# Output projection's low terms last, one more down block among the transposed scores, prefix sums in the routing, one register load a unit

**Profile.** The page is one execution under the profiler, slowest core; times in us unless marked ns, Lnnn a source line. Parts: engine busy times, 40 slices in busy tenths (PEclk is TensorE's granted clock), DMA queues, the critical chain, the costliest instruction groups (busy, mean ns, idle before and its releaser), DMA issues.

```text
span 2340.7 us, 54857 instructions
## 1 busy us (share of the span) xinstructions
PE 2265.2 (97%) x15488; PEld 1829.7 (78%) x15489; DVE 1676.0 (72%) x4896; ACT 1203.1 (51%) x2204; POOL 1418.7 (61%) x2357
## 2 busy tenths in 40 slices
PE   7799999999999999999999999999999999997997
PEld 6577788887888878788887788878788887776775
DVE  5877777777777777777777777777777777744664
ACT  2455554545555555554545555555554545544654
POOL 3456665556665566665556665566665556652766
PEclk7899999999999999999999999999999999998999
DMA  6334455445444444455455534444455445433552
GB/s 171 56 79 98 93 106 109 103 106 109 106 88 96 95 95 95 93 107 109 103 106 109 106 88 96 95 95 95 93 106 109 103 106 109 97 70 129 191 186 96
DMA packets 153805, 246.03 MB, mean 105 GB/s; under 512 B 36258, under 2 KB 96034, under 8 KB 153762
## 3 DMA queue, kind: packets, MB, share of 16 engines
q1 hardware_dynamic: 141092, 211.96, 42.8%
q0 software_dynamic: 12672, 33.58, 4.1%
HBM read 58.76 MB, written 52.43 MB: 48 GB/s over the span
## 4 chain that ended last, share of the span: by engine, by line
PE 83%; DVE 5%; issue 5%; ACT 3%; POOL 2%; DMA 1%; SPq 1%; DVEq 0%; POOLq 0%; ACTq 0%
PE ffn_bank L1329 23%; PE ffn_bank L1481 17%; PE score_bank L1432 9%; PE score_bank L1498 8%; PE mix_bank L1517 8%; PE mix_bank L1329 4%; PE score_bank L1329 3%; PE score_bank L1362 2%; PE ffn_bank L1689 2%; ACT probs L736 1%; PE mix_bank L1441 1%; PE score_bank L1689 1%; DVE cn_l L991 1%; PE mix_bank L1388 1%; DVE nT_l L991 1%
## 5 line engine op out<-in xcount | busy, mean ns | idle before, releaser
L736 ACT ACTIVATE probs<-score_bank 128x512 f32<-128x512 f32 (+1 forms) x1024 | 480.1, 555 | 183.0 <-PE score_bank L1498 182.9
L612 POOL TENSOR_SCALAR_AFFINE_SELECT probs<-probs 128x256 f32<-128x256 f32 x1280 | 567.3, 485 | 10.3 <-ACT probs L736 10.1
L1481 PE MATMUL ffn_bank<-w,hidden 128*128 128x256 f32 x2048 | 501.3, 381 | 0.0
L1481 PEld LDWEIGHTS ffn_bank<-w,hidden 128*128 128x128 f32 x2048 | 365.4, 190 | 39.9
L1088 DVE TENSOR_REDUCE row_max<-score_bank 128x2 f32<-128x256 f32 x1024 | 381.9, 414 | 0.0
L1081 DVE COPY_PREDICATED score_bank<-wraps_half,score_bank 128x128 f32<-128x128 uint32 x1024 | 250.3, 290 | 141.8 <-PE score_bank L1432 135.7
L721 ACT ACTIVATE hidden<-ffn_bank,b_col 128x512 f32<-128x512 f32 x256 | 176.2, 688 | 324.5 <-PE ffn_bank L1329 324.5
L1025 DVE COPY_PREDICATED probs<-wraps,v_ones 128x256 f32<-128x256 uint32 x512 | 284.0, 619 | 80.0 <-ACT probs L736 79.6
L1432 PE MATMUL score_bank<-k_stack,q_pad 96*128 96x192 f32 (+2 forms) x2048 | 322.7, 288 | 13.7 <-DVE row_max L1088 10.4
L1432 PEld LDWEIGHTS score_bank<-k_stack,q_pad 96*128 96x128 f32 x2048 | 297.5, 196 | 45.0 <-DVE row_max L1088 8.5
L1498 PE MATMUL score_bank<-q_pad,k_stack 98*128 98x512 f32 (+1 forms) x1024 | 317.8, 411 | 0.7 <-ACT probs L736 0.5
(11 more groups left out here) (200 smaller groups left out, 4010.2 us busy)
## 6 DMA issues: line engine op xcount, KB each, us to landing
q_pad<-q_h SPq DMA_DIRECT2D x512, 128.0 KB, 2.4
k_stack<-k_h SPq DMA_DIRECT2D x512, 64.0 KB, 2.0
q_pad<-q_l SPq DMA_DIRECT2D x256, 128.0 KB, 2.4
attended<-shape_constants SPq DMA_DIRECT2D x32, 544.0 KB, 10.1
x_in<-in_L_attn_x SPq DMA_DIRECT2D x32, 512.0 KB
k_stack<-k_l SPq DMA_DIRECT2D x256, 64.0 KB, 2.0
hidden<-attended SPq DMA_DIRECT2D x18, 512.0 KB, 4.0
ctxT<-attended SPq DMA_DIRECT2D x8, 512.0 KB, 4.1
```

The source lines that it names most:

```text
L612: done = nc.gpsimd.affine_select(out=block[:, s], in_=block[:, s], compare_op=ALU.is_ge, fill=0.0, base=0 if sign == 1 else WINDOW - P, pa ...
L736: nc.scalar.activation(probs[:, p % 4, 4 * P * kc:4 * P * kc + n], score_bank[kc][:, 0:n], ACT.Exp, scale=SCALE).then_inc(exp_done, 1)
L1481: last = mm(bank[:, D * (t % 2):D * (t % 2) + D], hidden[:, m, P * t:P * t + P], w2[:, m, :], start=m == 0, stop=m == NM - 1)
```

**Starting point.**

| what | value |
|---|---|
| time, median of 3 runs | 2343.99 us (2343.24 to 2345.04) |
| time of the profiled execution, and its span | 2342.44 us, 2340.7 us |
| TensorE (PE) busy | 2265.2 us, 97% |
| VectorE (DVE) / ScalarE (ACT) / GpSimd (POOL) busy | 72% / 51% / 61% |
| share of TensorE in the chain that ended last | 83% |
| mean granted clock of TensorE | 0.983 |
| one iteration, from a first matmul of `project_out` to the next (1003.06 to 1066.90) | 63.84 us |
| first iteration, the 28 matmuls of `route_ranks` (from 48.70) | 4.32 us and 1.85 us busy |
| last stage, two steps between the transposes of successive units (2164.85, 2170.51, 2175.71) | 5.66 us, 5.20 us |

**Task.**

```python
def attention_block(x):                      # on layernorm(x0); its output is added to x0
    h = layer_norm(x, ln1_w, ln1_b)
    q, k, v = h @ Wq + bq, h @ Wk + bk, h @ Wv + bv
    attn = softmax(q k^T / 4 + bias)         # bias: NEG_INF where j > i or i - j > 128
    x = x + (attn v) @ Wo + bo
    h2 = layer_norm(x, ln2_w, ln2_b)
    return x + gelu(h2 @ W1 + b1) @ W2 + b2

def tile_block(x):                           # on layernorm(x1); its output is added to x1
    idx = argmax(position_code @ sign(tile_sigs).T)      # 512 positions, 8 experts
    return x @ W[idx].T + b[idx]
```

**Modification.** It touches four places. In `project_out` all terms that read the high part of the context come first, for all four row tiles, and the terms with its low part last. In the steady iteration one down block moves behind the first transposed scores, and each block after it moves one place on; `down(c, 1, 3)` comes behind the input transposes of the first half and the first half of `scores_T(b, 3)`. The routing's ranks are made from sums over the one-hot rows, five more operations on VectorE and three matmuls in place of 28; the second half of the hidden bias moves behind the first transposed scores, and two small loads leave the first group. In the last stage one instruction reads the four expert numbers of a unit.

```diff
-            for i, v in enumerate((ln1_w, ln1_b, ln2_w, ln2_b)):
+            for i, v in enumerate((ln1_w, ln1_b)):
...
+            for i, v in enumerate((ln2_w, ln2_b)):
+                sp.dma_start(ln_col[:, 2 + i, :], col(v, KD), allow_slow_non_contiguous=True).then_inc(loaded, 16)
...
-                nc.vector.tensor_tensor(r_onehot, r_cand, spread(r_small[:, 1, :]), ALU.is_equal).then_inc(route_dve, 1)
+                link(nc.vector.tensor_tensor(r_onehot, r_cand, spread(r_small[:, 1, :]), ALU.is_equal))
+                nc.vector.memset(r_cand[:, 0, :], 0.0)
+                link(nc.vector.tensor_copy(r_cand[:, 1, :], r_onehot[:, 0, :]))
+                link(nc.vector.tensor_tensor(r_cand[:, 2, :], r_cand[:, 1, :], r_onehot[:, 1, :], ALU.add))
+                link(nc.vector.tensor_tensor(r_cand[:, 3, :], r_cand[:, 2, :], r_onehot[:, 2, :], ALU.add))
+                nc.vector.tensor_tensor(r_groups, r_cand[:, 3, :], r_onehot[:, 3, :], ALU.add).then_inc(route_dve, 1)
...
-                for c in range(NT):
-                    for c2 in range(c + 1):
-                        mm(ffn_bank[0][:, NE * c:NE * c + NE], const("before") if c2 == c else const("ones"),
-                           r_onehot[:, c2, :], start=c2 == 0, stop=c2 == c)
-                for c in range(NT):
-                    last = mm(ffn_bank[0][:, NE * NT:NE * NT + NE], const("ones"), r_onehot[:, c, :], start=c == 0,
-                              stop=c == NT - 1)
-                last.then_inc(route_mm, 1)
+                ranks = ffn_bank[0][:, 0:NE * NT]
+                mm(ranks, const("before"), r_onehot.rearrange("p c e -> p (c e)"), start=True, stop=False)
+                mm(ranks, const("ones"), r_cand.rearrange("p c e -> p (c e)"), start=False, stop=True)
+                mm(ffn_bank[0][:, NE * NT:NE * NT + NE], const("ones"), r_groups, start=True, stop=True).then_inc(route_mm, 1)
...
-            def project_out(c, u):
+            def project_out(c):
+
                 until(pe, cTh_done, c, KD)
-                for s in range(2):
-                    cols = slice(P * (2 * u + s), P * (2 * u + s) + P)
-                    last = split_product(score_bank[2 + u][:, D * s:D * s + D], [
-                        (cn_h[:, k, cols], cn_l[:, k, cols], wo_h[:, k, :], wo_l[:, k, :]) for k in range(KD)],
-                        rows=True, low=lambda: until(pe, cTl_done, c, KD))
-                last.then_inc(attn_ready, 1)
+                for low in range(2):
+                    if low:
+                        until(pe, cTl_done, c, KD)
+                    for t in range(NT):
+                        out_t = score_bank[2 + t // 2][:, D * (t % 2):D * (t % 2) + D]
+                        cols = slice(P * t, P * t + P)
+                        terms = [(cn_l[:, k, cols], wo_h[:, k, :]) for k in range(KD)] if low else \
+                            [(cn_h[:, k, cols], w[:, k, :]) for w in (wo_h, wo_l) for k in range(KD)]
+                        for i, (lhsT, rhs) in enumerate(terms):
+                            last = mm(out_t, lhsT, rhs, start=not low and i == 0 and t % 2 == 0,
+                                      stop=bool(low) and i == KD - 1 and t % 2 == 1,
+                                      skip_group_check=True)
+                        if low and t % 2:
+                            last.then_inc(attn_ready, 1)
...
-                    for i in range(2, 4):
-                        down(c, i // 4, i % 4)
+                    down(c, 0, 2)
...
                     scores_T(b, 0, (0, 1))
                     if c is not None:
-                        down(c, 1, 0)
+                        down(c, 0, 3)
                     scores_T(b, 0, (2, 3))
                     max_transposes(b, 1)
+                    if c is None:
+                        hidden_bias(1)
+                    if c is not None:
+                        down(c, 1, 0)
+                    scores_T(b, 1)
                     if c is not None:
                         down(c, 1, 1)
-                    scores_T(b, 1)
+                    scores_T(b, 2)
                     if c is not None:
                         down(c, 1, 2)
-                    scores_T(b, 2)
-                    if c is not None:
-                        down(c, 1, 3)
                     if ahead:
                         input_transposes(b + 1, c, (0,))
                     scores_T(b, 3, (0, 1))
+                    if c is not None:
+                        down(c, 1, 3)
                     context(b, 0, 0)
...
+                _, experts = nc.values_load_multi_w_load_instructions(
+                    unit_expert[0:1, bass.ds(n * RUN, RUN)], engines=[mybir.EngineType.PE], min_val=0, max_val=NE - 1)
...
                 for j in range(RUN):
-                    e = pe.value_load(unit_expert[0:1, bass.ds(n * RUN + j, 1)], min_val=0, max_val=NE - 1)
+                    e = experts[j]
```

More of the change, by code:

```diff
@@ L201, in build @@
         b1_mm = sem("b1_mm")
+        b1_done = sem("b1_done")
         route_mm = sem("route_mm")
@@ L364, in col @@
             return v.rearrange("(m p) -> p m", p=P)
-        NFIRST, NLOAD = 12, 8
+        NFIRST, NLOAD = 10, 10
         x_rows = x.rearrange("b (t p) d -> b p t d", p=P)
@@ L916, in output_bias, with hidden_bias @@
                 nc.vector.tensor_tensor(bo_row[:, :], mix_bank[0][:, 0:D], bo_row[:, :], ALU.add).then_inc(bo_done, 1)
-            def hidden_bias():
-                dve.wait_ge(b1_mm, 2)
-                link(nc.vector.tensor_tensor(b1_col[:, :], mix_bank[1][:, 0:NM], b1_col[:, :], ALU.add))
+            def hidden_bias(part):
+                dve.wait_ge(b1_mm, part + 1)
+                cols = slice(NM // 2 * part, NM // 2 * (part + 1))
+                nc.vector.tensor_tensor(b1_col[:, cols], (mix_bank, ffn_bank)[part][1][:, cols], b1_col[:, cols], ALU.add)\
+                    .then_inc(b1_done, 1)
             def route_choice():
@@ L932, in route_choice @@
                 link(nc.vector.tensor_reduce(r_small[:, 1, :], r_cand, AX_X, ALU.max))
-                nc.vector.tensor_tensor(r_onehot, r_cand, spread(r_small[:, 1, :]), ALU.is_equal).then_inc(route_dve, 1)
+                link(nc.vector.tensor_tensor(r_onehot, r_cand, spread(r_small[:, 1, :]), ALU.is_equal))
[4 more added lines that the diff above has]
+                nc.vector.tensor_tensor(r_groups, r_cand[:, 3, :], r_onehot[:, 3, :], ALU.add).then_inc(route_dve, 1)
+                dve.wait_ge(route_dve, 1)
             def route_starts():
@@ L1026, in last_masks @@
                 last.then_inc(last_ready, 1)
-                if isinstance(b, int) and b == 0 and p > 0:
-                    route_expert(p)
+                if isinstance(b, int) and b == 0 and 1 <= p <= NE // 2:
+                    for e in range(2 * p - 1, min(2 * p + 1, NE)):
+                        route_expert(e)
             def q_lo(b, g):
@@ L1161, in iteration @@
                             if c is None:
-                                hidden_bias()
+                                hidden_bias(0)
                         if ahead and STATS_FROM <= h < STATS_FROM + NT:
@@ L1285, in hidden_bias @@
                     for k in range(KD):
-                        last = mm(mix_bank[1][:, m:m + 1], w1_raw[:, k, P * m:P * m + P], ln_col[:, 3, k:k + 1],
+                        last = mm((mix_bank, ffn_bank)[part][1][:, m:m + 1], w1_raw[:, k, P * m:P * m + P], ln_col[:, 3, k:k + 1],
                                   start=k == 0, stop=k == KD - 1)
@@ L1355, in input_transposes @@
                         until(pe, qkl_done, 0, 6)
+                        pe.wait_ge(b1_done, 2)
                 transpose_rows(normed, input_bank, nT_ready, ks)
@@ L1555, in iteration @@
                 if c is not None:
-                    project_out(c, 0)
-                    project_out(c, 1)
+                    project_out(c)
                 if c is None:
@@ L1588, in iteration @@
                         max_transposes(b, 0)
-                    if c is None and m == 1:
-                        hidden_bias(1)
                     if c is None and m == 2:
@@ L1649, in iteration @@
                 else:
-                    for i in range(4, 8):
+                    for i in range(3, 8):
                         down(c, i // 4, i % 4)
```

**Outcome.** Slower: a run takes 1.6% more time than it did.

| what | before | after |
|---|---|---|
| time, median of 6 runs each | 2344.01 us | 2381.27 us |
| ratio of the times, 95% interval | | 1.0159 (1.0146 to 1.0172) |
| span of the profiled execution | 2340.7 us | 2378.8 us |
| start to VectorE's first sum behind the projection | 110.0 us | 107.6 us |
| a steady iteration, from that sum to the next one's (median of 31) | 63.83 us | 65.10 us |

The change costs 37 us. Nearly all of it lies in the steady iterations: 1.27 us in each, where the 31 stretches from one sum to the next together grew by 37.5 us. The start got 2.4 us shorter and the last stage 3.0 us longer; together that is the 38.1 us by which the span of the profiled execution grew.

The account below looks back on a forecast made before the run. TensorE, busy 97% of the span, was taken as the bound, with chains through VectorE deciding. 2344 + 15 + 21 - 10 - 4 = 2366 us; as some waits may overlap, the forecast was 2364 us, range 2330 to 2382.

Parts of the forecast that it names:

- The output projection delays the first pair of row tiles: Steady iterations: first two row tiles ready 0.5 us later, swallowing the quarter microsecond gained; times 31, 15 us lost.
- The last down block comes later: Steady iterations: block about 1.1 us later, 0.40 us slack; TensorE waits 0.7 us more for low input part, 21 us lost.
- The earlier transposed scores gain little: Steady iterations: the earlier exponentials gain little, as the last heads' maxima are not ready sooner; no size in the sum.
- The last stage gains 10 us by fewer register reads: Last stage: groups start 1.13 us apart, an estimated 0.07 us of it reading registers; times 136 groups, 10 us gained.
- The shorter ranks save 4 us at the start: First iteration: the shorter ranks save about 4 us.
- The strongest way to the other side: Neither chain later for TensorE, 8 us kept, register reads twice as dear (20 us), with ranks 2312 us; faster: 0.22.

**Why the prediction was right about the direction and wrong about the last stage.**

The forecast was 2364 us (2330 to 2382, slower with 0.72), and 2381.27 us was measured: inside the range, near its upper end. The main cause is the order of work on TensorE in the steady iterations, 1.27 us in each. With both moves of that order undone, and the rest of the change kept, the kernel took 2343.54 us, as before.

- *The output projection delays the first pair of row tiles, and the row transposes wait for it: 0.5 us an iteration, the saved wait for the low part swallowed.* Right, in mechanism and size. The instruction behind the row transposes starts 0.55 us later, counted from the projection's first matmul, and with the old projection alone an iteration took 0.54 us less. A version with the low terms last in each pair of tiles, first pair early, took 0.53 us less, so it is the lateness that costs. That version does without the wait for the low part and gains nothing by it.
- *The last down block comes later, VectorE does its sum, the masks and the input parts after it in its own order, and TensorE waits 0.7 us more for the low part.* Right in mechanism, too large: the wait grew from 0.28 to 0.56 us, and moving that block alone back made an iteration 0.30 us shorter. The arrival of TensorE at this wait was taken as unchanged; the wait at the first transposed scores (next point) had already made it later.
- *The earlier transposed scores gain little, as the maxima of the last heads are not ready sooner.* This stopped half way. If TensorE comes one block (0.68 us) sooner to something that is not ready, it waits: the row maxima end at 1049.56 and TensorE starts at 1049.61, 1.19 us behind the block's first matmul instead of 0.68 us. With the last block back in its place, an iteration is still 0.39 us longer than with all down blocks back. Both down terms together came to 0.69 us, by chance the 0.7 us that was put on one.
- *The last stage gains 10 us by fewer register reads.* This is the step that failed. The stage took 3.0 us more (205.8 us against 202.7 us). The saving inside the units came, and larger than estimated: the groups start about 0.98 us apart instead of 1.13 us (for example 2192.35 and 2193.34 in the changed kernel), 0.15 us less where 0.07 us had been put on a register read, and from the first to the last group of all units it is 98.2 us instead of 116.6 us. The prediction multiplied that saving by all groups and put the one read that takes the place of four at nothing. From a unit's transposes to its first product it is now 46.8 us in all instead of 30.3 us: in 16 units about 2 us instead of about 1 us. These are the 16 units where TensorE has just been waiting for the normalised rows of its transposes, so that little work lies ahead of the read to hide it. Another 3.8 us went between a unit's last group and the next transposes. That it is the read of the four registers is concluded from the trace and the program, and not tested. Four output buffers instead of two took away VectorE's waits for the scatters (40.4 us) and left the stage at 206.9 us, so these were not the limit.
- *The shorter ranks save 4 us at the start.* 2.4 us came. TensorE is through with the ranks in 1.2 us instead of 5.9 us (six matmuls in the trace instead of 28; in the program three calls instead of 14), but just ahead of them it now waits 2.28 us for row maxima, which VectorE makes behind its routing sums; which of the edits at the start gives how much was not tried apart.

In sum: 37.5 us lost in the steady iterations where 36 us were forecast, 3 us lost in the last stage where 10 us gained were forecast, and 2.4 us gained at the start instead of 4 us. Of the miss of 17 us, 13 us are the last stage. The strongest way to the other side, that neither chain gets later for TensorE, did not happen: both did.

**What to carry to other kernels.**

Where an in-order engine is busy for 97% of the span, ask of every moved block two things: who waits for its result, and is what the engine now meets sooner ready by then? Here two producers came later (the first pair of row tiles by 0.5 us, the last down block) and one consumer came one block (0.68 us) earlier, and that cost 0.54, 0.30 and 0.39 us an iteration, with not one matmul added there. And when small costs are gathered into one, ask what stands ahead of it: in the last stage four reads spread over a unit became one at its head; 18.4 us were saved inside the units, and 16.5 us were lost at their heads.

**What the runs showed of the hardware that was not expected.**

Single iterations are about 2 or 5 us longer in four of the variants: two of 31 with the old projection, two with the low terms last by pair, three with only the last down block back, 19 with four row buffers. The profiled executions of the kernel before, of the changed kernel and of those with all down blocks back had none, the first iteration left aside, which is 0.5 to 1.5 us longer. Each of these 26 iterations has one such stretched pair of masks as below (3.1 us, or 4.0 us with only the last down block back), and no other iteration of any trace has one. One of the longer ones, with the old projection, in the timelines of VectorE, GpSimd and TensorE:

```profile
858.55 3.12 DVE L1036 COPY_PREDICATED probs<-wraps,v_ones 128x256 f32<-128x256 uint32 x2
```
```profile
854.87 7.79 POOL L615 TENSOR_SCALAR_AFFINE_SELECT probs<-probs 128x256 f32<-128x256 f32 x20
```
```profile
861.72 0.86 PE L1527 MATMUL mix_bank<-probs,v_ones 128*32 128x256 f32 x16 [1.44 <-DVE probs L1036]
862.51 0.61 PE L1508 MATMUL score_bank<-q_pad,k_stack 98*128 98x512 f32 x2
864.18 1.19 PE L1338 MATMUL ffn_bank<-nT_h,wqkv_h 128*128 128x512 f32 x2 [1.06 <-DVE nT_l L1002]
```

Two masks on VectorE (copies under a predicate into `probs`) take 3.12 us, where an iteration before took 1.12 us for the same two; the longest single one of the run is 2.58 us and the median 0.65 us. GpSimd works beside them on `probs` too, through 20 selects without a gap. TensorE then waits twice, and its granted clock falls. The windows table of that run (length, busy time and count of PE, PEld, DVE, ACT and POOL, then the granted clock, the DMA share and GB/s):

```profile
860.00:864.00 4.00, 1.69 (x20) 0.71 (x18) 4.00 (x7) 2.12 (x5) 2.68 (x8) 0.99 0.66 53
864.00:868.00 4.00, 3.81 (x18) 2.42 (x22) 3.30 (x9) 1.85 (x4) 1.69 (x5) 0.50 0.00 0
868.00:872.00 4.00, 4.00 (x31) 1.90 (x24) 1.38 (x3) 1.43 (x3) 2.47 (x6) 0.65 0.00 0
872.00:876.00 4.00, 4.00 (x43) 2.54 (x42) 2.70 (x5) 4.00 (x9) 3.32 (x7) 1.00 0.00 0
```

TensorE was busy for 1.69 of 4 us, and in the next 4 us its clock is at half, 1.2 GHz, to be full again from 872. The other longer iteration of the same execution has the same stretched pair and the same two waits, but its clock stayed full:

```profile
214.16 0.86 PE L1527 MATMUL mix_bank<-probs,v_ones 128*32 128x256 f32 x16 [1.44 <-DVE probs L1036]
216.63 0.71 PE L1338 MATMUL ffn_bank<-nT_h,wqkv_h 128*128 128x512 f32 x2 [1.06 <-DVE nT_l L1002]
```
```profile
216.00:220.00 4.00, 3.37 (x32) 1.95 (x36) 4.00 (x9) 2.60 (x7) 2.05 (x5) 1.00 0.07 13
```

So the waits alone cost 2 us (66.55 us against 64.56 us), and with the fallen clock they cost 5 us (69.50 us).

The Trainium skill, page "SBUF — State Buffer", section "Who interferes with whom", states that a VectorE instruction with two inputs in SBUF contends with a GpSimd instruction that reads SBUF. The trace agrees as far as it goes: the masks have two such inputs, the selects read `probs`, and the stretched pair ran beside an unbroken row of selects. But the same pair ran beside such a row in 1.12 us, and why a single one is held for up to 2.6 us here was not tried. Nor is it known why four row buffers for the last stage make it frequent.
